# Last stores on another queue, one transpose moved up, one weight slice moved back, and five maxima moved to GpSimd

**Profile.** How to read it: one execution, slowest core, us unless ns; L and a number is a source line. 1 busy time by engine, 2 the same in 40 slices (tenths; PEclk the granted TensorE clock), 3 DMA queues, 4 the chain that set the end, 5 groups by cost and what they waited for, 6 DMA issues and landing times.

```text
span 677.0 us, 13739 instructions; the slowest of 8 cores (672.0 to 677.0 us)
## 1 busy us (share of the span) xinstructions
PE 626.7 (93%) x4597; PEld 303.4 (45%) x4666; DVE 467.2 (69%) x696; ACT 356.9 (53%) x571; POOL 63.0 (9%) x115
## 2 busy tenths in 40 slices
PE   3889888999999999999999999999999999996993
PEld 1335444444444444444444444444444444442441
DVE  4148886777777778777777787777777877755661
ACT  3338675765654555556545555565454555642230
POOL 6100000100000000000000000000000000000000
PEclk9999999899999999999999999999999999997997
DMA  8999998957687666666776755668866764656253
GB/s 174 177 177 191 173 190 115 191 123 151 154 171 154 156 133 131 159 144 156 172 164 135 158 129 141 149 156 172 163 137 145 128 156 116 127 125 140 63 129 120
DMA packets 179300, 100.58 MB, mean 149 GB/s; under 512 B 161760, under 2 KB 162016, under 8 KB 179232
## 3 DMA queue, kind: packets, MB, share of 16 engines
q1 hardware_dynamic: 160752, 41.77, 37.7%
q0 software_dynamic: 18480, 57.94, 32.3%
HBM read 53.81 MB, written 16.78 MB: 104 GB/s over the span
## 4 chain that ended last, share of the span: by engine, by line
PE 79%; DMA 12%; issue 2%; DVE 2%; SPq 2%; ACT 0%; POOL 0%; DVEq 0%; ACTq 0%; POOLq 0%
PE R L175 70%; DMA xs<-x 9%; PE R L301 2%; PE R L244 2%; DMA kT<-phi 2%; PE R L293 1%; PE kva L271 1%; DMA lnAT<-lnA 1%; SPq L1003 1%; SPq L1004 1%; PE kva L175 1%; PE kvb L175 1%; DMA lnBT<-lnB 1%; DVE bn L514 0%; SPq L1011 0%
## 5 line engine op out<-in xcount | busy, mean ns | idle before, releaser
L175 PE MATMUL R<-wo,YT 128*128 128x512 bf16 x468 | 107.9, 384 | 4.3 <-issue 3.9
L175 PE MATMUL R<-wf,lnBT 128*128 128x512 bf16 x430 | 99.8, 386 | 6.7 <-DMA lnBT<-lnB 6.6
L175 PE MATMUL R<-wk,lnAT 128*128 128x512 bf16 x461 | 104.7, 379 | 0.2
L175 PE MATMUL R<-wv,lnAT 128*128 128x512 bf16 x462 | 104.6, 379 | 0.1
L175 PE MATMUL R<-wq,lnAT 128*128 128x512 bf16 x435 | 99.0, 379 | 4.6 <-issue 3.9
L559 DVE TENSOR_TENSOR rot<-qk,tabS_s 128x2048 bf16<-128x2048 bf16 x32 | 39.2, 1225 | 61.4 <-ACT qk L786 61.2
L175 PEld LDWEIGHTS R<-wo,YT 128*128 128x128 bf16 x496 | 46.6, 98 | 56.2 <-issue 2.6
L819 ACT CAST Asb<-R 128x512 bf16<-128x512 f32 x128 | 65.9, 610 | 10.2 <-PE R L244 10.2
L780 ACT CAST qk<-R 128x512 bf16<-128x512 f32 x64 | 36.8, 588 | 62.2 <-PE R L175 56.6
L175 PEld LDWEIGHTS R<-wv,lnAT 128*128 128x128 bf16 x464 | 45.1, 98 | 54.3
L175 PEld LDWEIGHTS R<-wk,lnAT 128*128 128x128 bf16 x464 | 45.1, 98 | 54.1
(11 more groups left out here) (100 smaller groups left out, 683.8 us busy)
## 6 DMA issues: line engine op xcount, KB each, us to landing
xs<-x POOLq DMA_DIRECT2D x30, 512.0 KB, 5.2
xr<-x POOLq DMA_DIRECT2D x29, 512.0 KB, 4.2
out<-xr POOLq DMA_DIRECT2D x29, 512.0 KB, 4.2
wq<-wqT POOLq DMA_DIRECT2D x4, 512.0 KB, 16.4
wk<-wkT POOLq DMA_DIRECT2D x4, 512.0 KB, 24.1
wv<-wvT POOLq DMA_DIRECT2D x4, 512.0 KB, 33.8
wo<-woT POOLq DMA_DIRECT2D x4, 512.0 KB, 45.1
wf<-wfT POOLq DMA_DIRECT2D x4, 512.0 KB, 26.9
```

The lines of the kernel that those rows point to most:

```text
L175: m = pe.matmul(bank(b), lhs[:, k, :], w[:, k * D + half * 512:k * D + half * 512 + 512], start=(k == 0), stop=(k == 7))
```

**Old kernel.**

- time, median of 3 runs: 677.66 us (676.77 to 679.76)
- profiled execution: 678.77 us, span of its slowest core 677.0 us
- TensorE matmul busy: 626.7 us, 93% of the span
- VectorE, ScalarE, GpSimd busy: 467.2, 356.9, 63.0 us
- mean granted TensorE clock, 8 cores: 0.985 to 0.989
- chain that ended last: TensorE 79%, DMA 12%

**Reference program.**

```python
x = x + attn(layernorm(x), Wq, Wk, Wv, Wo)   # causal linear attention, 16 heads of 64
x = x + layernorm(x) @ sign(Wf).T
# attn: q, k = rope(x @ Wq.T), rope(x @ Wk.T); phi(z) = elu(z) + 1
#       K_sum += phi(k); KV += phi(k) outer v
#       y = (phi(q) @ KV) / max(phi(q) . K_sum, 1e-6);  out = y @ Wo.T
```

**Patch.** Four things. The stores of chunks 28 to 31 are issued by SyncE (before: only the second half of chunk 31). In the last iteration the transpose of LN for chunk 25 is issued before those of q and k. The last slice of wf is loaded later, and x of chunk 8 earlier. And for chunks 2 to 6 GpSimd takes max(rot, 0) in VectorE's place; VectorE's count of rope steps is adapted.

```diff
+GMAX = range(2, 7)
+        g_max = sem("g_max")
+        def ropes(c):
+            return 5 * c - sum(e < c for e in GMAX)
...
-                ve.wait_ge(v_rope, 5 * c + 4)
-                ve.tensor_scalar(out=rot[:], in0=rot[:], scalar1=0.0, scalar2=None,
-                                 op0=ALU.max).then_inc(v_rope, 1)
+                ve.wait_ge(v_rope, ropes(c) + 4)
+                if c not in GMAX:
+                    ve.tensor_scalar(out=rot[:], in0=rot[:], scalar1=0.0, scalar2=None,
+                                     op0=ALU.max).then_inc(v_rope, 1)
...
             def feature(c):
                 ve.wait_ge(a_ex, c + 1)
-                ve.wait_ge(v_rope, 5 * c + 5)
+                if c in GMAX:
+                    ve.wait_ge(g_max, c - 1)
+                else:
+                    ve.wait_ge(v_rope, ropes(c) + 5)
...
             def store(c):
-                cols = D if c < N - 1 else 512
-                gp.wait_ge(v_res2, 2 * (c + 1) if c < N - 1 else 2 * c + 1)
-                gp.dma_start(out=out_d[c * 128:(c + 1) * 128, 0:cols],
-                             in_=x_buf(c)[:, 0:cols]).then_inc(s_out[c % NR], 16)
+                gp.wait_ge(v_res2, 2 * (c + 1))
+                gp.dma_start(out=out_d[c * 128:(c + 1) * 128, :],
+                             in_=x_buf(c)[:]).then_inc(s_out[c % NR], 16)
+            def maximum(c):
+                gp.wait_ge(v_rope, ropes(c) + 4)
+                gp.tensor_scalar(out=rot[:], in0=rot[:], scalar1=0.0, scalar2=None,
+                                 op0=ALU.max).then_inc(g_max, 1)
...
+            maximum(2)
             gp.wait_ge(d_kT[0], slotq(2))
             load_w(wf, wf_d, "wf", 2)
             load_r(0)
+            maximum(3)
             gp.wait_ge(d_kT[1], slotq(3))
             load_x(7)
+            load_x(8)
+            maximum(4)
             gp.wait_ge(d_kT[0], slotq(4))
+            load_r(1)
+            maximum(5)
+            maximum(6)
+            gp.wait_ge(d_1T[1], slot1(7))
             load_w(wf, wf_d, "wf", 3)
-            load_r(1)
-            gp.wait_ge(d_kT[1], slotq(5))
-            load_x(8)
-            gp.wait_ge(d_1T[1], slot1(7))
             load_r(2)
             load_x(9)
-            for i in range(I0, N + 7):
-                c = i - 7
+            for i in range(I0, N + 4):
...
                 transpose_y(i - 2)
                 if has(i + 1):
                     transpose_ln1(i + 1)
-                transpose_qk(i)
-                transpose_ln2(i - 6)
+                    transpose_qk(i)
+                    transpose_ln2(i - 6)
+                else:
+                    transpose_ln2(i - 6)
+                    transpose_qk(i)
...
-            sy.wait_ge(v_res2, 2 * N)
-            sy.dma_start(out=out_d[(N - 1) * 128:N * 128, 512:],
-                         in_=x_buf(N - 1)[:, 512:]).then_inc(s_last, 16)
-            sy.wait_ge(s_last, 16)
+            for c in range(N - NR, N - 1):
+                sy.wait_ge(v_res2, 2 * (c + 1))
+                sy.dma_start(out=out_d[c * 128:(c + 1) * 128, :],
+                             in_=x_buf(c)[:]).then_inc(s_last, 16)
+            for half in range(2):
+                cs = slice(half * 512, (half + 1) * 512)
+                sy.wait_ge(v_res2, 2 * (N - 1) + half + 1)
+                sy.dma_start(out=out_d[(N - 1) * 128:N * 128, cs],
+                             in_=x_buf(N - 1)[:, cs]).then_inc(s_last, 16)
+            sy.wait_ge(s_last, 16 * (NR + 1))
```

More of the change, by code:

```diff
@@ L563, in rope_products @@
                     op=ALU.mult).then_inc(v_rope, 1)
-                ve.wait_ge(v_rope, 5 * c + 1)
+                ve.wait_ge(v_rope, ropes(c) + 1)
                 ve.tensor_tensor(
@@ L573, in rope_parts @@
                 t = qk[c % 3]
-                ve.wait_ge(v_rope, 5 * c + 2)
+                ve.wait_ge(v_rope, ropes(c) + 2)
                 ve.tensor_tensor(out=rot[:], in0=rot[:], in1=t[:],
                                  op=ALU.add).then_inc(v_rope, 1)
-                ve.wait_ge(v_rope, 5 * c + 3)
+                ve.wait_ge(v_rope, ropes(c) + 3)
                 ve.tensor_scalar(out=t[:], in0=rot[:], scalar1=0.0, scalar2=None,
                                  op0=ALU.min).then_inc(v_rope, 1)
-                ve.wait_ge(v_rope, 5 * c + 4)
-                ve.tensor_scalar(out=rot[:], in0=rot[:], scalar1=0.0, scalar2=None,
-                                 op0=ALU.max).then_inc(v_rope, 1)
+                ve.wait_ge(v_rope, ropes(c) + 4)
+                if c not in GMAX:
+                    ve.tensor_scalar(out=rot[:], in0=rot[:], scalar1=0.0, scalar2=None,
+                                     op0=ALU.max).then_inc(v_rope, 1)
             def rope(c):
@@ L799, in exponent @@
             def exponent(c):
-                ac.wait_ge(v_rope, 5 * c + 4)
+                ac.wait_ge(v_rope, ropes(c) + 4)
                 ac.activation(qk[c % 3][:], qk[c % 3][:], AF.Exp).then_inc(a_ex, 1)
@@ L970, in _ @@
             load_r(0)
+            maximum(3)
             gp.wait_ge(d_kT[1], slotq(3))
             load_x(7)
+            load_x(8)
+            maximum(4)
             gp.wait_ge(d_kT[0], slotq(4))
+            load_r(1)
+            maximum(5)
+            maximum(6)
+            gp.wait_ge(d_1T[1], slot1(7))
             load_w(wf, wf_d, "wf", 3)
-            load_r(1)
-            gp.wait_ge(d_kT[1], slotq(5))
-            load_x(8)
-            gp.wait_ge(d_1T[1], slot1(7))
             load_r(2)
             load_x(9)
-            for i in range(I0, N + 7):
-                c = i - 7
+            for i in range(I0, N + 4):
                 if i < N:
                     gp.wait_ge(d_kT[(i - 1) % 2], slotq(i - 1))
-                if has(c - 1):
-                    store(c - 1)
+                if has(i - 8):
+                    store(i - 8)
                 if has(i + 3):
@@ L991, in _ @@
                     load_r(i - 4)
-            store(N - 1)
             for j in range(NR):
-                gp.wait_ge(s_out[j], 16 * (N // NR))
+                gp.wait_ge(s_out[j], 16 * (N // NR - 1))
         @block.sync
```

**Estimate beforehand.** TensorE was taken to bound the kernel, so only removing its waits could pay: 677.7 - 8 (end) - 0.5 (last stores) + 2.5 (start) = 671.7 us, range 667 to 676.5 us.

**Outcome.** Run time stayed within half a per cent, up by 0.36%.

The changed kernel takes 679.84 us (median of 20 runs) where the kernel before takes 677.84 us (median of 20). The ratio is 1.0036, 95% interval 1.0021 to 1.0051: slower by a third of a per cent. The ratio leaves out the two executions of each kernel that ran in a slower state of the chip. The profiled execution took 681.04 us, the span of its slowest core is 679.3 us (before: 677.0 us).

A forecast was written before the change was run, and what follows sets the result against it.

The forecast's parts named there:

- the account of the start: Chunks 2 to 6: late phi and sign cost more than the removed kT wait wins; 2.5 us lost net.
- A maximum on GpSimd was put at 2 to 4 us: Start: no row prices a GpSimd maximum; estimated at 2 to 4 us from ScalarE's 1.91 us on the same tile.
- the maximum of chunk 4 makes phi late: Start: phi of chunk 4 comes 4 to 6 us late, VectorE holds chunk 3's mask product, TensorE waits some 3.5 us.
- The sign of wf: Start: wf's last slice goes out after chunk 6's maximum, so ScalarE's sign ends some us later, holding up q's eviction.
- the wait of 6.6 us for the transpose of LN of chunk 25: Near the end: transpose issued first lands before TensorE asks; the 6.6 us go, about 8 us gained with faster matmuls.
- The forecast's 2.3 us for the slow matmuls: Near the end, after the lnBT wait: 31 matmuls need 6.7 us instead of 9.25 us; another 2.3 us of lowered clock go.
- The 3.5 us for kT of chunk 5: Start: wf's last slice no longer stands before kT of chunk 5, removing 3.5 us and over 1 us of slow clock.
- The last stores: End of the kernel: 0.5 us gained from the last stores.
- The way to a slower kernel that the forecast named: Start: maximum 6 us or more, phi of chunks 4 to 6 8 us or more late, sign too; some 13 us lost, 682 us.

**Why the prediction was wrong.**

The forecast was 671.7 us, 6 us faster; measured were 679.84 us, 2 us slower. **The main cause is the GpSimd maxima: they alone cost 16 us.** With the five maxima put back on VectorE and all else of the change kept, the kernel takes 663.78 us; with the maxima alone moved to GpSimd in the old kernel it takes 694.1 us against 677.78 us. The other parts of the change together gain 14.0 us (677.78 - 663.78), and the sum of the two comes out a little above zero. The loss is in the start, on every core: from the scores of chunk 0 to those of chunk 6 the median of the eight cores took 73.4 us before, 90.0 us after, and 73.8 us with the maxima back on VectorE.

The step that failed is the account of the start: a GpSimd maximum of 2 to 4 us that delays only what waits for it or stands behind it on GpSimd, and so "2.5 us lost at the start, net of what it wins". On the profiled cores the scores of chunk 6 came 13.5 us later than before, at 154.05 instead of 140.55 us.

- *A maximum on GpSimd was put at 2 to 4 us, from ScalarE's 1.91 us on a tile of that size (the row is of qk, not of rot).* It takes 5.35 to 5.39 us. The GPSIMD Engine Reference page of the Trainium skill (4.1 Engine selection) calls one-input work on GpSimd "roughly line-rate"; the trace does not agree, with 5.35 us against VectorE's 0.69 us, and it decides.
- *The maximum was charged only to those who wait for it.* It also holds VectorE's mask product, whose two inputs both lie in SBUF: three of these ran 4.66, 5.31 and 3.42 us beside a GpSimd maximum instead of 1.22 us. TensorE waited 3.37 and 2.08 us for two of them and 3.35 us for an eviction behind the third, 8.8 us of its 10.8 us of new waits in the start. With 20 GpSimd operations of the same kind that nobody waits for, the 663.78 us became 708.31 us, and the mask product beside one took 4.65 us: the hold alone costs time. The Trainium skill, SBUF — State Buffer (Who interferes with whom), says that a VectorE instruction with two SBUF inputs contends with a GpSimd instruction that reads SBUF; the trace agrees, with 4.65 for 1.22 us, and with VectorE's PSUM-fed residuals at their usual 1.29 us for two.
- *That the maximum of chunk 4 makes phi late was right in kind.* phi of chunk 4 waited 3.72 us for it, the mask product of chunk 3 came late behind phi, and TensorE waited 1.96 us there, where some 3.5 us were forecast. By the waits the hold is the larger part of the loss. With the maxima alone moved, one mask product escaped the hold on two cores; they took 87.1 and 85.9 us from the scores of chunk 0 to those of chunk 6, the other six 89.0 to 91.2 us. The wait of phi and the hold were not run apart.
- *The sign of wf "ends some us later" was right.* It ended at 150.62 us instead of 135.14 us. The cause given, the maximum of chunk 6 in front of the load, makes 5.35 us of it; the rest came because the start was already late: the transpose that the load waits for went out 10.8 us later than with the maxima on VectorE. It cost little: TensorE waited 0.69 us for the eviction of q behind it, and with the maxima alone moved and the load in its old place the scores of chunk 6 came just as late, at 154.14 us.
- *TensorE's clock.* It was granted in full from 66 to 100 us before the change and at 0.85 on average after it, once TensorE began to wait for VectorE; 2.4 GHz is the full level, 1.2 GHz the other. After each of the four waits 16 matmuls of a projection took 4.25, 5.57, 5.30 and 5.30 us instead of 3.62 us, together 5.9 us more; the kernel before had one such group in the start, 5.31 us behind its wait for kT. The forecast gave these no number.

What was right: the wait of 6.6 us for the transpose of LN of chunk 25 went, with the slow matmuls behind it; from the scores of chunk 30 to those of chunk 31 it took 16.1 instead of 24.9 us, a gain of 8.85 us where 8 were forecast. (The forecast's 2.3 us for the slow matmuls should by its own figures, 9.25 - 6.7, be 2.55.) What was missed behind it: on the slowest core TensorE, with that wait gone, met the next one. The transpose of lnB for chunk 26 took 8.9 us to land, YT of chunk 31 came late behind it, and 4.1 us were given back before the last residual. This is read from the traces; the move of the LN transpose alone was not run.

The 3.5 us for kT of chunk 5 went too, but won little. They had stood on two of the eight cores; and with the maxima back on VectorE a wait of 2.08 us for kT of chunk 4, with slow matmuls behind it, took their place on the slowest core. Its scores of chunk 6 came 1.5 us earlier than before (139.09 against 140.55 us), where 3.5 us and over 1 us of clock had been forecast.

The last stores were mis-sized the other way: 0.5 us forecast, 5.4 us measured with only them moved (672.33 us against 677.78 us). The span ended 9.8 us after VectorE's last operation before and 3.3 us after it with the stores on SyncE. So it is luck that the 14.0 us of these three parts are close to the some 13 us that the forecast's terms for them add up to (8, 0.5, 3.5 and over 1).

The way to a slower kernel that the forecast named has a loss of 13 us at the start, close to the 13.5 us measured, but by another way: a maximum of 6 us or more that makes phi 8 us late, and the sign too. The maximum took 5.35 us, and most of TensorE's waiting was for held mask products. The time fell within 0.5% of the old one, to which the forecast gave a chance of 0.19.

**What to carry to other kernels.**

An operation moved to GpSimd was paid three times here: by its own duration, by what stood behind it in GpSimd's order (loads), and by VectorE's mask products, with two inputs in SBUF, which ran on until shortly before it ended. So what VectorE will do in the time that it runs counts as much as who waits for its result, and its price should be measured in that kernel before it is put where TensorE depends on VectorE within a few us. Before a wait is counted as a gain, look for it on the other cores: the 6.6 us for lnBT stood on all eight, the 3.5 us for kT on two. At the end of a kernel, compare the span's end with the landing of the last store: if some us lie between, try another issuing queue for the last stores.

**What the hardware showed that was not expected.**

- A GpSimd maximum with zero over 128x2048 bf16 takes 5.35 us in place on rot; on a tile of its own, where it begins while VectorE's maximum is running, 5.85 us (median of 20). VectorE takes 0.69 us.
- VectorE's mask product, when held, ended 0.64 or 0.65 us before the recorded end of the GpSimd operation in all three cases of the changed kernel, and 0.65 us before it in the run with the idle operations (312.17 against 312.82 us). Operations with a PSUM source were not held.
- Whose record begins first does not by itself tell who is held. A mask product that began 0.56 us before the maximum (83.57 against 84.13 us) took 5.31 us all the same. In the kernel with the maxima alone moved, two that began 0.87 and 0.95 us before it kept their 1.23 us. Records on GpSimd are rough, so the order in which the two really began is not shown.
- With the last stores on GpSimd the span ends 9.8 or 9.9 us after the last residual, with all of them on SyncE 2.4 to 3.4 us after it, in the two and four profiles of each kind here. The cause on GpSimd's side stays open.
